# A new order of work inside the blocks of a pipelined attention and feed-forward kernel

## What was changed

The order of the calls in `blocks` changes on four engines, and some lags change with it.

- TensorE: `prob_sums` comes ahead of the g product and sooner in the block; `transpose_sums` comes sooner in its block; the transposes of the normed x come behind `values`; the g product comes after the third pair of scores.
- VectorE: `hidden` and `output` run one block later, behind the first maxima; `gate` comes behind the second maxima; `invert_sums` comes sooner; `scale_rows` comes at the start of the next block; the statistics (`moments`) come one block sooner.
- ScalarE: `copy_sums` comes sooner; all four tiles of `apply_norm` are in one block (i = 6 and i = 2); `high_hidden` comes later in its block.
- GpSimd: `add_residual` goes from block 5 to block 4, between the two additions of probabilities; `inverse_deviation` goes from between the additions of blocks 6 and 2 to the end of blocks 5 and 1.
- The queue of transfers sends the high part of the negated maxima as soon as it is there.

```diff
-LAG_RESID = 21
+LAG_RESID = 20
+LAG_STAT = 21
 LAG_NORM = 22
...
+LAG_STAT2 = 33
...
 (queue: spread_neg)
+                sp.wait_ge(neghi_done, b.u(g) + 1)
+                sp.dma_start(... neg_hi ...)
                 sp.wait_ge(neglo_done, b.u(g) + 1)
...
 (GpSimd: blocks)
+                    if adds:
+                        add_tiles(e, ei // 4, ei % 4, 0)
+                    if i == 4 and (b := at(s, i, LAG_RESID)):
                         add_residual(b)
                     if splits and t == HT - 1:
                         split_hidden(h, t)
-                    if adds:
-                        add_tiles(e, ei // 4, ei % 4, 0)
-                    if i == 6 and (b := at(s, i, LAG_NORM)):
-                        inverse_deviation(b, 0)
-                    if i == 2 and (b := at(s, i, LAG_NORM2)):
-                        inverse_deviation(b, 1)
                     if adds:
                         add_tiles(e, ei // 4, ei % 4, 1)
...
+                    if i == 5 and (b := at(s, i, LAG_STAT)):
+                        inverse_deviation(b, 0)
+                    if i == 1 and (b := at(s, i, LAG_STAT2)):
+                        inverse_deviation(b, 1)
...
 (TensorE: blocks; MISC has "sum" ahead of "g" to match)
                     half_ffn(s, i, 0, general)
+                    if i % 4 == 1:
+                        prob_sums(s, i)
                     key_scores(s, i, 1)
                     scores(s, i, 1)
                     if i % 4 == 0:
                         transpose_x(s, i)
+                    if i % 4 == 2:
+                        transpose_sums(s, i)
+                    key_scores(s, i, 2)
+                    scores(s, i, 2)
                     if i % 4 == 1:
                         make_g(s, i)
-                    key_scores(s, i, 2)
-                    scores(s, i, 2)
+                    values(s, i)
                     if i == 7:
                         transpose_x1(s, i, 0)
                     if i == 0:
                         transpose_x1(s, i, 1)
-                    values(s, i)
-                    if i % 4 == 1:
-                        prob_sums(s, i)
                     key_scores(s, i, 3)
                     scores(s, i, 3)
                     half_ffn(s, i, 1, general)
...
-                    if i % 4 == 2:
-                        transpose_sums(s, i)
...
 (ScalarE: blocks)
-                    high_hidden(s, i)
-                    if i == 7 and (b := at(s, i, LAG_NORM + 1)):
-                        apply_norm(b, 0, range(2, T), x1_done)
-                    if i == 3 and (b := at(s, i, LAG_NORM2 + 1)):
-                        apply_norm(b, 1, range(2, T), y_done)
                     tanhs(s, i)
+                    if i % 4 == 1:
+                        copy_sums(s, i)
                     exps(s, i, 1)
+                    if i == 6 and (b := at(s, i, LAG_NORM)):
+                        apply_norm(b, 0, range(2), x1_done)
+                    if i == 2 and (b := at(s, i, LAG_NORM2)):
+                        apply_norm(b, 1, range(2), y_done)
                     if i % 4 == 0:
                         high_x(s, i)
+                    high_hidden(s, i)
+                    exps(s, i, 2)
                     if i % 4 == 1:
                         high_g(s, i)
-                    exps(s, i, 2)
...
                     if i == 6 and (b := at(s, i, LAG_NORM)):
-                        apply_norm(b, 0, range(2), x1_done)
+                        apply_norm(b, 0, range(2, T), x1_done)
                     if i == 2 and (b := at(s, i, LAG_NORM2)):
-                        apply_norm(b, 1, range(2), y_done)
+                        apply_norm(b, 1, range(2, T), y_done)
...
 (VectorE: blocks; hidden and output now take LAG_FFN + 1)
+                    hidden(s, i)
+                    output(s, i)
+                    if i % 4 == 0:
+                        scale_rows(s, i - 1)
+                    maxima(s, i, 1)
                     gate(s, i)
-                    maxima(s, i, 1)
                     if i % 4 == 0:
                         low_x(s, i)
+                    if i % 4 == 2:
+                        invert_sums(s, i)
+                    maxima(s, i, 2)
                     if i % 4 == 1:
                         low_g(s, i)
-                    if i == 6 and (b := at(s, i, LAG_NORM)):
+                    if i == 5 and (b := at(s, i, LAG_STAT)):
                         moments(b, 0, range(2, T), x1_summed, b.n + 1)
-                    if i == 2 and (b := at(s, i, LAG_NORM2)):
+                    if i == 1 and (b := at(s, i, LAG_STAT2)):
                         moments(b, 1, range(2, T), y_read, b.n * 2 + 2)
-                    maxima(s, i, 2)
...
                     maxima(s, i, 3)
-                    hidden(s, i)
-                    output(s, i)
-                    if i % 4 == 2:
-                        invert_sums(s, i)
-                    if i % 4 == 3:
-                        scale_rows(s, i)
-                    if i == 5 and (b := at(s, i, LAG_NORM - 1)):
+                    if i == 4 and (b := at(s, i, LAG_STAT - 1)):
                         moments(b, 0, range(2), x1_summed, b.n + 1)
-                    if i == 0 and (b := at(s, i, LAG_NORM2 - 2)):
+                    if i == 0 and (b := at(s, i, LAG_STAT2 - 1)):
                         moments(b, 1, range(2), y_read, b.n * 2 + 1)
```

More of the change, by code:

```diff
@@ L341, in spread_neg @@
             def spread_neg(b, g):
+                sp.wait_ge(neghi_done, b.u(g) + 1)
+                sp.dma_start(g_stack[NROW:NROW + 1, slots_of(b, g), :].bitcast(F32),
+                             neg_hi[:].bitcast(F32)).then_inc(neg_in[g], 16)
                 sp.wait_ge(neglo_done, b.u(g) + 1)
-                for i, src in enumerate((neg_hi, neg_lo)):
-                    sp.dma_start(g_stack[NROW + i:NROW + i + 1, slots_of(b, g), :].bitcast(F32),
-                                 src[:].bitcast(F32)).then_inc(neg_in[g], 16)
+                sp.dma_start(g_stack[NROW + 1:ROWS, slots_of(b, g), :].bitcast(F32),
+                             neg_lo[:].bitcast(F32)).then_inc(neg_in[g], 16)
             def blocks(s):
@@ L450, in blocks @@
                     splits = t < HT and (h := at(s, i, LAG_LO))
-                    if i == 5 and (b := at(s, i, LAG_RESID)):
+                    if adds:
+                        add_tiles(e, ei // 4, ei % 4, 0)
+                    if i == 4 and (b := at(s, i, LAG_RESID)):
                         add_residual(b)
@@ L533, in sum_low_weights @@
                 mm(ps_f[0:1, 0, 0:1], lo_max[:, 1:2], sum_into[:, 0:1], start=False, stop=True).then_inc(flag_mm, 1)
-            MISC = [("x", 0, LAG_TX), ("x1t", 0, LAG_X1T), ("g", 1, LAG_G), ("sum", 1, LAG_SUM), ("c", 1, LAG_G), ("sumt", 2, LAG_SUMT),
+            MISC = [("x", 0, LAG_TX), ("x1t", 0, LAG_X1T), ("sum", 1, LAG_SUM), ("g", 1, LAG_G), ("c", 1, LAG_G), ("sumt", 2, LAG_SUMT),
                     ("neg", 3, LAG_NEG), ("proj", 3, LAG_PROJ),
-                    ("x", 4, LAG_TX), ("g", 5, LAG_G), ("sum", 5, LAG_SUM), ("c", 5, LAG_G),
+                    ("x", 4, LAG_TX), ("sum", 5, LAG_SUM), ("g", 5, LAG_G), ("c", 5, LAG_G),
                     ("sumt", 6, LAG_SUMT), ("neg", 7, LAG_NEG), ("x1t", 7, LAG_X1T), ("proj", 7, LAG_PROJ)]
@@ L882, in blocks @@
                         copy_attention(s, i)
-                    if i % 4 == 1:
-                        copy_sums(s, i)
                     exps(s, i, 3)
@@ L1050, in hidden @@
             def hidden(s, i):
-                b, t = at(s, i, LAG_FFN), (i - LAG_FFN) % BLOCKS
+                b, t = at(s, i, LAG_FFN + 1), (i - LAG_FFN - 1) % BLOCKS
                 if b and t < HT:
@@ L1059, in output @@
             def output(s, i):
-                b, pair = at(s, i, LAG_FFN), (i - LAG_FFN) % BLOCKS - HT
+                b, pair = at(s, i, LAG_FFN + 1), (i - LAG_FFN - 1) % BLOCKS - HT
                 if b and pair >= 0:
```

## The computation

```
xh = x.reshape(b_, s_, H, DH)
q, k, v = lowrank(xh, Uq, Vq, bq), lowrank(xh, Uk, Vk, bk), lowrank(xh, Uv, Vv, bv)
scores = einsum('bqhd,bkhd->bhqk', q, k) / DH ** 0.5
x = layernorm(x + einsum('bhqk,bkhd->bqhd', softmax(scores), v))
gate, up = einsum('bsd,hd->bsh', x, w_gate / 127), einsum('bsd,hd->bsh', x, w_up / 127)
x = layernorm(x + einsum('bsh,dh->bsd', silu(gate) * up, w_down / 127))
```

## Where the time went without the edit

| | before |
|---|---|
| time, median of 3 | 1970.34 us (1966.87 to 1971.79) |
| the profiled execution's own time | 1968.62 us |
| its span | 1966.8 us |
| TensorE (PE) busy | 1745.0 us, 89% |
| GpSimd (POOL) busy | 1391.3 us, 71% |
| VectorE (DVE) busy | 1298.5 us, 66% |
| ScalarE (ACT) busy | 1129.7 us, 57% |
| one addition of probabilities on POOL (L412) | 2381 ns, 256 of them |
| one norm activation on ACT (L836) | 592 ns, 256 of them |
| mean granted TensorE clock | 0.979 |

### Its profile

The page is one execution under the profiler, slowest core; times in us unless marked ns, Lnnn a source line. Parts: engine busy times, 40 slices in busy tenths (PEclk is TensorE's granted clock), DMA queues, the critical chain, the costliest instruction groups (busy, mean ns, idle before and its releaser), DMA issues.

```text
span 1966.8 us, 33440 instructions
## 1 busy us (share of the span) xinstructions
PE 1745.0 (89%) x9704; PEld 1126.9 (57%) x9704; DVE 1298.5 (66%) x2422; ACT 1129.7 (57%) x2122; POOL 1391.3 (71%) x903
## 2 busy tenths in 40 slices
PE   5688999998998999899899989989998998999985
PEld 4345666555565655656655656655565665566554
DVE  4656667776666677667667666767766766766643
ACT  1356666665665666556566656656665665666642
POOL 0267678777777877777777767787786788677772
PEclk9799999999999999999999999999999999999998
DMA  3445444453444444344345434434534444544200
GB/s 98 87 99 98 98 100 92 97 109 71 89 98 96 91 104 100 68 101 98 85 97 109 80 81 98 102 85 104 105 76 88 98 94 88 109 80 86 59 22 22
DMA packets 114068, 175.20 MB, mean 89 GB/s; under 512 B 16704, under 2 KB 51136, under 8 KB 113856
## 3 DMA queue, kind: packets, MB, share of 16 engines
q1 hardware_dynamic: 113856, 172.62, 41.8%
HBM read 53.02 MB, written 16.78 MB: 35 GB/s over the span
## 4 chain that ended last, share of the span: by engine, by line
PE 48%; ACT 17%; issue 16%; DVE 14%; POOL 3%; ACTq 1%; DMA 0%; SPq 0%; DVEq 0%; POOLq 0%
PE ps_f L692 9%; PE ps_st L617 8%; PE ps_f L706 7%; PE ps_s L595 6%; PE ps_pv L632 6%; DVE row_neg L999 5%; ACT tanh_g L851 4%; ACT x L836 4%; PE ps_m L643 3%; ACT probs L817 3%; ACT hid_hi L858 3%; PE ps_m L663 3%; DVE gt_lo L991 2%; PE ps_m L674 2%; DVE stats L1028 2%
## 5 line engine op out<-in xcount | busy, mean ns | idle before, releaser
L999 DVE TENSOR_REDUCE row_neg<-ps_s 128x1 f32<-128x512 f32 x1024 | 681.6, 680 | 197.6 <-PE ps_s L595 196.1
L817 ACT ACTIVATE probs<-ps_st 128x512 f32<-128x512 f32 x1024 | 590.3, 589 | 348.3 <-PE ps_st L617 344.3
L412 POOL TENSOR_TENSOR tile_sum<-tile_sum,probs 128x1024 f32<-128x1024 f32 x256 | 602.7, 2381 | 8.0 <-ACT probs L817 8.0
L408 POOL TENSOR_TENSOR tile_sum<-probs 128x1024 f32<-128x1024 f32 x128 | 306.1, 2393 | 277.8 <-PE ps_m L643 203.9
L617 PE MATMUL ps_st<-g_stack,k_stack 100*128 100x512 f32 x1024 | 454.4, 444 | 43.9 <-ACT probs L817 26.3
L595 PE MATMUL ps_s<-k_stack,g_stack 98*128 98x512 f32 x1024 | 425.8, 417 | 40.2 <-DVE row_neg L999 17.7
L692 PE MATMUL ps_f<-x_t,gu_hi 128*128 128x512 f32 x1536 | 423.0, 398 | 10.8 <-DVE tanh_g L1047 9.6
L617 PEld LDWEIGHTS ps_st<-g_stack,k_stack 100*128 100x128 f32 x1024 | 195.4, 191 | 297.8 <-ACT probs L817 161.9
L692 PEld LDWEIGHTS ps_f<-x_t,gu_hi 128*128 128x128 f32 x1536 | 287.6, 190 | 77.3 <-DVE tanh_g L1047 13.1
L632 PE MATMUL ps_pv<-probs,x_v 128*32 128x512 f32 x2048 | 277.7, 615 | 0.0
L442 POOL TENSOR_TENSOR hid_lo<-hid,hid_hi 128x512 fp32r<-128x512 f32 x192 | 245.7, 1286 | 11.6 <-ACT hid_hi L858 11.6
(11 more groups left out here) (113 smaller groups left out, 1710.2 us busy)
## 6 DMA issues: line engine op xcount, KB each, us to landing
k_stack<-xt SPq DMA_DIRECT2D x256, 128.0 KB, 2.5
g_stack<-gt_hi SPq DMA_DIRECT2D x128, 256.0 KB
x_a<-in_L_attn_x SPq DMA_DIRECT2D x32, 512.0 KB, 5.6
k_stack<-xt SPq DMA_DIRECT2D x256, 64.0 KB, 2.1
g_stack<-gt_lo SPq DMA_DIRECT2D x64, 256.0 KB
x_v<-in_L_attn_x SPq DMA_DIRECT2D x64, 256.0 KB, 4.2
x_r<-in_L_attn_x SPq DMA_DIRECT2D x32, 512.0 KB, 5.2
out_x<-x SPq DMA_DIRECT2D x32, 512.0 KB, 2.6
```

The source lines that it names most:

```text
L408: nc.gpsimd.tensor_tensor(total, probs[:, (here - 1) % RING, heads, :], probs[:, here % RING, heads, :], ALU.add).then_inc(add_done, 1)
L412: nc.gpsimd.tensor_tensor(total, total, probs[:, here % RING, heads, :], ALU.add).then_inc(add_done, 1)
L817: nc.scalar.activation(probs[:, here % RING, j, :], ps_st[:, j % 2, :], ACT.Exp).then_inc(exp_done, 1)
L999: v.tensor_reduce(row_neg[:, g, q, j:j + 1], ps_s[:, q % 2, :], AX.X, ALU.max, negate=True).then_inc(max_done, 1)
```

## On the chip

The kernel now needs 1.8% more time.

The changed kernel took 2002.65 us (median of 4, 2001.54 to 2003.65) against 1968.61 us for the kernel before (4 runs), a ratio of 1.0183 with a 95% interval of 1.0163 to 1.0204. It became 34 us slower, where 67 us less had been forecast.

The account below looks back on a forecast made before the run. TensorE, busy 89% of the span, was taken to set the pace. 1970 - 101 (named waits) + 13 (shape) + 29 (given back) = 1911, lowered to 1903 us for exponential waits; 8 times in 10 between 1865 and 1945 us.

Parts of the forecast that it names:

- it can only win back the gaps between them: TensorE, busy 89% of the span: its products stay as they are, so the change only closes gaps between them.
- The named waits of 101 us: TensorE: transposes of maxima for reciprocal 46, sums' product for low g 13, normed x's transposes for low x 30, norm 12.
- The waits of the key scores for the exponentials: TensorE: some waits for exponentials go too, which takes the forecast from 1911 to 1903 us.
- The residual's addition and the norm activations: GpSimd and ScalarE: a new wait of the sums' product and bunched norm activations cost 0.9 us a batch, 29 us.
- The change of shape: TensorE: the sums' product, no longer beside the like-shaped value products, adds a shape change, 0.2 x 64 = 13 us.
- The way to slower: Residual's addition felt whole each batch (76 us), norm activations delay exponentials (77 us): 2035 us; chance of slower 0.09.

## Afterwards

### Why the prediction was wrong

**The step that failed: "it can only win back the gaps between them".** The prediction held that, since the products on TensorE stay the same, a new order can only close gaps. It asked of each waiting instruction whether its own producer now comes sooner, and never asked of the instructions that were moved back who waits for them. The g product moved back by one pair of scores and the sums' product (for every half batch, by about 1.7 us of PE's work). Its result goes through two splits (ScalarE, VectorE) and 784 KB of transfers into `g_stack`, and the first scores of the half batch, two blocks on, need it. From the product to those scores took 10.8 us before, with no room left, and 11.0 us after; but PE's own work between the two now took only 9.1 us, and it stood for 1.9 us there, and for 1.6 us in the other half of the batch. This wait is 100.6 us in the whole trace against 7.7 us before. With the g product and the sums' product back in their old order, and all the rest of the change kept, the kernel took 1867.7 us against 2002.65 us: that one part costs 135 us (82 us of PE's idle time and 54 us of its busy time), and it is the main cause of the outcome. The other way round, that part alone in the kernel before gave 1990.6 us against 1967.6 us.

**The named waits of 101 us would go: right in the main.** In the traces they sum to 99.0 us before and 1.1 us after. But the new wait for `g_stack`, which grew by 93 us, stands ahead of some of them and hides them: with the g product alone moved in the kernel before, that of the transposes for the reciprocal fell from 42.9 to 1.0 us. The better test is the changed kernel with the g product back in its place: three of the four are gone there too, and the fourth, of the sums' product for the low part of g, is 21 us. The waits of the key scores for the exponentials, for which the prediction took off 8 us, fell from 26.3 to 0.3 us. What the rest of the order is worth is seen with the g product in its old place: 1867.7 us is 5.1% below the kernel before, 100 us. (PE's busy time is 27 us lower there too, 1717.7 against 1745.0 us. The clock does not explain it, as it fell in 6 stretches there and in 5 before. A matmul of 512 columns is counted as 0.39 us, but its neighbours start 0.23 us apart; each gap lays the tail of the one ahead bare. That this is the reason is an argument from those rows, not a measurement of its own.)

**No term for the clock.** The granted clock was taken as it was, 0.979; it became 0.956. Behind waits of 1.8 to 2.0 us ahead of the scores in block 7, the clock fell to 0.50 for about 3.5 us in 20 of the 25 cases from 200 to 1800 us. With the falls behind other waits that makes 24 stretches against 5, and 44 us of full clock against 9. With the high rows of g sent sooner the waits were about 1 us, the clock fell 4 times, and PE's busy time for the same matmuls was 36 us less. So the clock is a second price of the same wait, and not of denser work: at 92% busy, with the g product back, it was 0.981. The page "TensorE: Matmul & The Clock Gate" of the Trainium skill (section "HAM oscillation — how this bites in real kernels") tells of a kernel whose waits for transfers let the clock drop again and again between bursts of matmuls. The trace agrees, with its down product at 0.21 us a matmul behind the wait and 0.12 us elsewhere. That kernel's waits are of some 3 to 5 us, though, and here waits of 1.8 to 2.0 us were enough.

**The residual's addition and the norm activations would give back 29 us: too much.** The sums' product waits 6.3 us in all for GpSimd, and the key scores 0.3 us for the exponentials. The wait for GpSimd was in part hidden behind that for `g_stack`: with the high rows of g sent sooner it was 9.1 us, in 17 times and not in 2. Not foreseen were 26.6 us in which the transposes of x wait for the scaled projection, now one block later. That the two new waits add up to about the 29 us is luck.

**The change of shape would cost 13 us: the pace behind it was confirmed, the sum not measured.** Behind the sums' product the next two starts lie 0.34 us apart, as they did before the change, against 0.23 us from the second to the third. PE's timeline of the changed kernel in block 5:

```profile
1034.05 0.50 PE L621 MATMUL ps_st<-g_stack,k_stack 100*128 100x512 f32 x1
1034.39 0.40 PE L599 MATMUL ps_s<-k_stack,g_stack 98*128 98x512 f32 x1
1034.62 0.40 PE L621 MATMUL ps_st<-g_stack,k_stack 100*128 100x512 f32 x1
```

No run changed this alone.

**The way to slower was the wrong one.** It named the residual's addition on GpSimd and the norm activations on ScalarE holding PE up, at 2035 us. The addition does stand there, 2.38 us long as before; this is GpSimd's timeline in block 4 of the changed kernel:

```profile
1027.94 2.38 POOL L428 TENSOR_TENSOR x<-x,x_r 128x1024 f32<-128x1024 f32 x1 [0.35 <-DVE x L1023]
```

but the wait that it was to cause stayed at 6.3 us in all, and not 76. The kernel ended slower through a chain that the prediction did not name at all.

### What to carry to other kernels

When a product is moved back in an engine's list, follow its result to the last reader, through splits and transfers, and measure in the trace the time from producer to reader against the length of the chain; a chain that shows no wait may have no room left. Waits in series hide one another: a new one of 89 us cost 23 us where four old ones could shrink behind it, and 135 us hung on it once those were gone. The part of a change that costs can hide a larger part that gains: here one part cost 135 us and the rest gained 100 us, so such a change is worth taking apart before it is dropped.

### What the runs showed of the hardware

The transfer of the g rows took the same time whatever lay around it. In the traces of all six kernels the packets with the g and c rows (784 KB) ran from 1.3 to 7.4 us behind the issue, which is about 130 GB/s, whether the c rows were issued 2 or 4 us behind the g rows, and whether or not other loads followed.

What followed changed only the end. From the issue to the scores that waited it was 8.88 us in the changed kernel in block 7 and 8.72 us in block 3, 8.73 us (block 3) with the high rows sent sooner, and 8.85 us (block 7) with the g product late in the kernel before. With the load of x_v a block later it was 8.83 us in block 7, where two other loads still follow, and 8.45 us in block 3, where none does.

The clock's answer to a wait was steep in this kernel. Behind waits of 1.8 to 2.0 us ahead of the scores and the down product of block 7 the granted clock fell to 0.50 in 20 of 25 cases, and behind the 26 waits of 1.5 to 1.7 us in block 3 of the same run in none. With g late in the kernel before, it fell behind 2 of some 55 waits, both of 1.7 us, and not behind one of 1.9 us. What decides between the two was not tested.
